# Attention and expert kernel on one core: finer groups at the start, a shorter gather lead at the head of two expert stages

## The edit

Five edits, in one diff:

1. Stage A's variances, powers and coefficients go in eight groups of four tiles, at steps that two tables give (`RAISED` for POOL, `SHIFTED` for VectorE; VectorE's variances stand at places written out in the loop). POOL's iotas stand ahead of the first power. TensorE does twelve transposes of a constant ahead of the first step (`KEEP_START`).
2. The one-hot slots are made and waited for in four quarters, and `KEEP_SLOTS` is 18 instead of 22.
3. ScalarE copies w1 one step earlier: for incidences 0 and 1 ahead of the loop, then for s + 1 at the end of step s.
4. VectorE loads its list of tiles ahead of the loop.
5. The gathers: in stage n = 0 gather j waits for j − 3 transpositions; in stage n = 1 so do gathers up to the twelfth index, and those above wait for j − 8 as before. Scatters stand behind the same gathers as before.

```diff
-GROUP_STEPS = {0: 1, 2: 2, 4: 3}
+RAISED = {0: (1,), 1: (2, 3), 2: (4,), 3: (5,), 4: (6,), 5: (7,)}
+SHIFTED = {0: (0,), 1: (1,), 2: (2, 3), 3: (4,), 4: (5,), 5: (6,), 6: (7,)}
-KEEP_SLOTS, KEEP_ROUTE, KEEP_RANK, KEEP_GATHER, KEEP_STATS = 22, 28, 8, 44, 14
-AHEAD = 8
+KEEP_SLOTS, KEEP_ROUTE, KEEP_RANK, KEEP_GATHER, KEEP_STATS, KEEP_START = 18, 28, 8, 44, 14, 12
+AHEAD, SLOW = (3, 8), 12
...
-                for s in range(-AHEAD, NT + 2):
-                    j = s + AHEAD
+                for s in range(-AHEAD[n], NT + 2):
+                    j = s + AHEAD[n]
                     if j < T:
                         after(pool, f["g"][j % G_RING], 16 * (j // G_RING))
-                        after(pool, f["T"], s)
+                        after(pool, f["T"], s if n == 0 or j > SLOW else j - AHEAD[0])
...
             pe.wait_ge(ld_c, 48)
+            keep_clock(KEEP_START, bank[7][:, 0:P])
...
-                    if c % (T // 2) == 0:
-                        pe.wait_ge(rt["slots"], 2 * n + c // (T // 2) + 1)
+                    if c % (T // 4) == 0:
+                        pe.wait_ge(rt["slots"], 4 * n + c // (T // 4) + 1)
...
+                def copy_weights(j):
+
+                    if j % LIST == 0:
+                        expert[:] = loaded(mybir.EngineType.Activation, te, j, min(LIST, NT - j), E - 1)
+                    after(act, f["y"], j - 3)
+                    act.activation(w1[j % 4][:, :], WE[:, bass.ds(expert[j % LIST], 1), 0:W1_LEN
+                                                       ].rearrange("p a w -> p (a w)"), ACT.Copy).then_inc(f["w1"], 1)
+
+                copy_weights(0)
+                copy_weights(1)
...
+                    if 1 <= s < NT - 1:
+                        copy_weights(s + 1)
...
-            per = T // 4
+            per = T // 8
...
-                if st.base in GROUP_STEPS and st.on(-1, B):
-                    variances(GROUP_STEPS[st.base])
                 if st.base == 0:
-                    coefficients(0)
-                if st.base - 2 in GROUP_STEPS and st.on(-1, B):
-                    coefficients(GROUP_STEPS[st.base - 2])
+                    variances(1)
+                for g in SHIFTED.get(st.base, ()):
+                    coefficients(g)
...
+                if st.base == 0:
+                    variances(2)
+                    variances(3)
...
+                if st.base == 1:
+                    variances(4)
...
+                if st.base in (2, 3, 4):
+                    variances(st.base + 3)
...
+                dve.wait_ge(rt["te"], n + 1)
+                tile = loaded(mybir.EngineType.DVE, ti, 0, LIST, T - 1)
                 for st in incidences(dve, 2):
-                    s = st.base + (0 if isinstance(st.turn, int) else TURN * st.turn)
-                    if (s - 2) % LIST == 0 and st.on(2, NT):
+                    s = st.base
+                    if s - 2 == LIST:
                         tile = loaded(mybir.EngineType.DVE, ti, s - 2, min(LIST, NT - (s - 2)), T - 1)
```

More of the change, by code:

```diff
@@ L406, in _ @@
             for st in steps(pool, B, 3, 7, 4, ahead=1):
-                if st.base in GROUP_STEPS and st.on(-1, B):
-                    deviations(GROUP_STEPS[st.base])
+                for g in RAISED.get(st.base, ()):
+                    deviations(g)
                 if st.on(1, B):
@@ L811, in _ @@
                     p, q = st.item(1), st.slot(1, 2)
-                    act.wait_ge(a_coef, 4 if st.base > 5 else p // 4 + 1)
+                    act.wait_ge(a_coef, 8 if st.base > 6 else p // 2 + 1)
                     after(act, tails[0]["x"], p - 1)
@@ L851, in experts_scalar @@
                 act.wait_ge(rt["te"], n + 1)
+                expert = []
+                def copy_weights(j):
[6 more added lines that the diff above has]
+                copy_weights(1)
                 for st in incidences(act, 1):
-                    s = st.base + (0 if isinstance(st.turn, int) else TURN * st.turn)
-                    if s % LIST == 0 and st.on(0, NT):
-                        expert = loaded(mybir.EngineType.Activation, te, s, min(LIST, NT - s), E - 1)
+                    s = st.base
                     if st.on(0, T):
@@ L860, in experts_scalar @@
                                        ACT.Copy).then_inc(f["xgT"], 1)
-                    if st.on(0, NT):
-                        j = st.item(0)
-                        after(act, f["y"], j - 3)
-                        act.activation(w1[st.slot(0, 4)][:, :], WE[:, bass.ds(expert[s % LIST], 1), 0:W1_LEN
-                                                                  ].rearrange("p a w -> p (a w)"), ACT.Copy).then_inc(f["w1"], 1)
                     if st.on(1, NT):
@@ L1014, in variances @@
                 cs = slice(g * per, (g + 1) * per)
-                dve.wait_ge(ld_x[g], 16)
+                dve.wait_ge(ld_x[g // 2], 16)
                 for c in range(g * per, (g + 1) * per):
@@ L1154, in route_vector @@
                                   ALU.mult).then_inc(rt["col"], 1)
-                for g in range(2):
-                    cs = slice(g * T // 2, (g + 1) * T // 2)
-                    dve.tensor_tensor(oneh_slot[:, :, cs], slot_tab[:, :, cs], place[:, cs].unsqueeze(1).to_broadcast([P, P, T // 2]),
+                for g in range(4):
+                    cs = slice(g * T // 4, (g + 1) * T // 4)
+                    dve.tensor_tensor(oneh_slot[:, :, cs], slot_tab[:, :, cs], place[:, cs].unsqueeze(1).to_broadcast([P, P, T // 4]),
                                       ALU.is_equal).then_inc(rt["slots"], 1)
```

13 lines of the change are left out of this document (6 added, 7 removed).

## The program it belongs to

```python
x = x + attn_a(layernorm(x))     # layernorm twice inside; softmax of k over tokens; context = k^T v
x = x + ffn(layernorm(x))
x = x + attn_b(layernorm(x))     # 32 best keys for each query, softmax over them
x = x + ffn(layernorm(x))

def ffn(x):                      # x: [4096, 128]
    probs = softmax(x @ Wr + br)              # 8 experts
    gate, idx = max(probs), argmax(probs)     # one expert for each token
    h1 = relu(x @ W1[idx] + b1[idx])          # 128 -> 512
    return (h1 @ W2[idx] + b2[idx]) * gate    # 512 -> 128
```

## Baseline

| | us |
|---|---|
| median of three runs | 532.79 |
| range of the three | 527.59 to 532.92 |
| profiled execution, its own time | 529.25 |
| span of its trace | 527.4 |
| TensorE busy | 439.6 (83%) |
| VectorE busy | 370.9 (70%) |
| ScalarE busy | 334.8 (63%) |
| POOL busy | 286.2 (54%) |

### Profiler output for the unedited kernel

How to read it: one execution, slowest core, us unless ns; L and a number is a source line. 1 busy time by engine, 2 the same in 40 slices (tenths; PEclk the granted TensorE clock), 3 DMA queues, 4 the chain that set the end, 5 groups by cost and what they waited for, 6 DMA issues and landing times.

```text
span 527.4 us, 11612 instructions
## 1 busy us (share of the span) xinstructions
PE 439.6 (83%) x3031; PEld 388.3 (74%) x3031; DVE 370.9 (70%) x1517; ACT 334.8 (63%) x918; POOL 286.2 (54%) x329
## 2 busy tenths in 40 slices
PE   2689997949999997899989999999679487878991
PEld 1579886849999985677767777777559486867891
DVE  5789987616666641899999999999957064443661
ACT  1458872027767635999999999999410265444660
POOL 4763442264440016998888888886201734566452
PEclk9989997788999999999999999999666889788996
DMA  8932233032331111011111211120020421212010
GB/s 240 328 111 75 62 91 72 21 100 57 101 102 41 37 37 27 10 36 38 30 32 36 55 33 30 32 52 21 21 41 12 105 56 47 60 52 72 31 37 20
DMA packets 45210, 32.42 MB, mean 61 GB/s; under 512 B 13664, under 2 KB 39648, under 8 KB 45152
## 3 DMA queue, kind: packets, MB, share of 16 engines
q1 hardware_dynamic: 40032, 19.11, 13.0%
q0 software_dynamic: 5120, 12.62, 9.3%
HBM read 19.10 MB, written 12.62 MB: 60 GB/s over the span
## 4 chain that ended last, share of the span: by engine, by line
PE 39%; DVE 29%; issue 14%; ACT 4%; POOL 3%; another core or an unknown queue 2%; DMA 1%; DVEq 1%; POOLq 0%; ACTq 0%; SPq 0%
PE bank L654 14%; PE bank L644 13%; DVE wk L1359 8%; DVE m L1356 7%; PE bank L520 2%; DVE wk L1300 2%; PE bank L635 2%; PE bank L612 2%; DVE wk L1306 1%; DVE xf L1287 1%; DVE X L1275 1%; PE bank L685 1%; DVE stat L1236 1%; DVE lg L1314 1%
## 5 line engine op out<-in xcount | busy, mean ns | idle before, releaser
L654 PE MATMUL bank<-WE,hT 128*128 x624 | 88.8, 288 | 20.6 <-DVE hT L1201 13.0
L431 POOL DMA_INDIRECT big<-rows,gidx x64 | 61.4, 959 | 68.8 <-DVE gidx L1172 26.6
L654 PEld LDWEIGHTS bank<-WE,hT 128*128 128x128 f32 x624 | 81.0, 203 | 22.9 <-issue 22.9
L644 PE MATMUL bank<-X,w 128*128 x624 | 87.9, 286 | 8.3 <-ACT X L859 5.8
L644 PEld LDWEIGHTS bank<-X,w 128*128 128x128 f32 x624 | 79.8, 200 | 11.6 <-issue 11.6
L1201 DVE TENSOR_SCALAR hT<-bank,w 128x128 f32<-128x128 f32 x156 | 47.6, 346 | 49.3 <-issue 15.6
L859 ACT ACTIVATE X<-bank 128x128 f32<-128x128 f32 x64 | 17.8, 278 | 82.2 <-PE bank L635 53.1
L685 PE MATMUL bank<-xbT,WB 128*128 128x256 f32 x224 | 56.4, 392 | 8.8 <-ACT iq L912 8.2
L872 ACT ACTIVATE hT<-bank,w 128x128 f32<-128x128 f32 x156 | 48.5, 365 | 17.4 <-PE bank L644 13.0
L864 ACT ACTIVATE w<-WE 128x644 f32 x78 | 57.3, 735 | 1.6 <-DVE big L1213 1.1
L451 POOL DMA_INDIRECT X<-x,pidx x32 | 33.1, 1034 | 45.2 <-DMA x<-big 37.4
(11 more groups left out here) (162 smaller groups left out, 994.3 us busy)
## 6 DMA issues: line engine op xcount, KB each, us to landing
WE<-w_experts SPq DMA_DIRECT2D x2, 2048.0 KB, 12.2
rows<-xf SPq DMA_DIRECT2D x32, 128.0 KB, 2.3
rows<-X SPq DMA_DIRECT2D x32, 128.0 KB, 2.8
X<-x SPq DMA_DIRECT2D x4, 512.0 KB, 6.3
x<-big SPq DMA_DIRECT2D x32, 64.0 KB, 1.5
big<-rows,gidx POOLq DMA_INDIRECT x64
WB<-w_idx SPq DMA_DIRECT2D x1, 640.0 KB, 5.4
WE<-b SPq DMA_DIRECT2D x1, 512.0 KB, 12.0
```

Of the source, the lines that this page charges most:

```text
L431: pool.indirect_dma_start(xg[:, j, :], None, rows_dram[n], bass.IndirectOffsetOnAxis(ap=gidx[:, j:j + 1], axis=0)).then_inc(f["g"][j % G_R ...
L644: mm = pe.matmul(bank[r + 2 * (k // 2)][:, k % 2 * P:(k % 2 + 1) * P], w1[st.slot(1, 4)][:, k * P:(k + 1) * P], moving, start=True, stop=True)
L654: mm = pe.matmul(bank[4 + r][:, 0:D], hT[r][:, k, :], WE[:, bass.ds(expert[(s - 2) % EXPERTS], 1), W2_AT + k * D:W2_AT + (k + 1) * D].rear ...
```

## Timing with the edit

The kernel now needs 3.4% less time.

The changed kernel takes 513.81 us (median of four runs, 511.23 to 516.41) against 532.79 us; the ratio is 0.9664, 95% interval 0.9599 to 0.9729. The forecast of 513 us is met. By the two profiled executions, on which the sum was made, the gain is 529.25 − 513.83 = 15.4 us against 16.0 forecast; the median of before lies 3.5 us above its profiled execution, which makes the difference of the medians larger. The sum came out almost right, but its term for the start was wrong by 4.3 us and its term for the second expert stage by 3 us, with opposite signs.

A forecast was written before the change was run, and what follows sets the result against it. TensorE bounds the stages' inside; their heads lose 9.24 and 9.14 us while gathers issue densely. First stage with routing −9.0, second −7.0, start 0: 529.25 − 16.0 = 513.2 us, range 505 to 525.

The forecast's parts named there:

- its term for the start: Start of the kernel, iotas first and groups of four: put at 0, between −3.5 us and +1.6 us.
- its term for the second expert stage: Second expert stage with its routing and small gains: −7.0 us, between bounds of 6.0 and 8.9 us of gain.
- The main mechanism: Heads of both expert stages: TensorE's results are announced late while gathers issue without pause; −7.7 us in the first stage.
- gathers 0 to 3 go at once, each later one waits: First stage's head: the burst of twelve gathers (15 us) becomes four (5 us); about 1.5 us of the 9.24 us loss stays.
- the head of 6 to 8 us: Sign of being right: in both heads the fourth second product starts 6 to 8 us after the first.
- The weights and the list: Expert-stage heads: copying w1 earlier gives −0.7 us per stage; loading VectorE's tile list earlier gives nothing alone.
- part of the 9.24 already: First stage's head: VectorE's list load lies within the 9.24 us loss of the first three tiles, so moving it adds nothing.
- the late end: Start: iotas begin at 7.32 us, behind POOL's empty stretch, and the start ends 1.6 us later.
- Rival A: Start: iotas come late, at 7.32 us or so, +1.6 us, all else as forecast; 515 us, chance 0.25.
- rival B: Both heads: short bursts of four and five gathers also delay TensorE's results, losing about half each gain; 521 us, chance 0.20.
- The quarters: Routing ahead of each expert stage: TensorE starts after a quarter of the one-hot slots, not half; −0.6 us per stage.
- Rival D: Expert stages: gathers land too late, TensorE waits for each tile; slower, 538 us, chance 0.05.

## Review

### Why the prediction was right, and where its steps were not

*The main mechanism held.* Dense gathers hold back the news of TensorE's results; the run that undoes the gathers' change, the one that has it alone and the spaced one show it from three sides. In the first expert stage −7.7 us were forecast for the gathers; the run with the gathers alone has 7.8 (88.28 to 80.47), the changed kernel 7.7 with all its edits, between first gather and last second product.

*But the dense run was mis-sized.* The step "gathers 0 to 3 go at once, each later one waits" counted four; seven went, because the first three transpositions follow each other within 2 us and release gathers 4 to 6 in time. What stayed of the loss in the head is 8.41 − 5.70 = 2.7 us by the chain instead of 1.5, but 1.2 of it is only the first second product coming sooner (next paragraph): with the gathers alone, also seven in a row, 6.86 − 5.70 = 1.2 us stay. So the size of the term was right although the run it was counted from was not, and that is luck. The signs that the prediction named show it: the head of 6 to 8 us came out at 8.2 and 7.8 by the timeline, and gathers wait for a transposition from the eighth on, not from the fifth. It also read VectorE and ScalarE as going on together at the end of the dense run; VectorE did (116.33 against 116.29), ScalarE 2.3 us later.

*The weights and the list gave nothing in the heads.* −0.7 us per stage were forecast for the first copy of w1. The first second product did come 1.2 and 1.0 us sooner after the first gather. But what is ready sooner then waited longer: with and without these edits the fourth second product comes 14.9 to 15.0 us after the first gather. That the end of the dense run sets this, on GpSimd's schedule, fits the rows and is not shown by a run of its own. It is the step that I had seen for VectorE's list ("part of the 9.24 already") and not for the weights.

*The start was wrong by 4.3 us.* I put 0, nearer the late end, on the ground that no row of GpSimd lies between 0.9 and 7.32 and that the page spoke for the late end; the iotas began at 1.00. The early end, −3.5, was the right one, and the true gain a little beyond it (4.3 us at the last kneg and at the first gather, 3.5 on the mean of the runs). Rival A falls. The twelve transposes, put at 0 as well, delay the first transposition of data by 1.25 us, of which nothing can be found at the last kneg. The figure of the Trainium skill ("GPSIMD Engine Reference", section 2.1, Instruction dispatch), 5.95 us for the first call into a freshly loaded kernel behind the configuration instruction, was not seen for an iota: 0.1 us lie between the two here.

*The second stage was wrong by 3 us the other way.* −7.0 us were forecast, with the small gains, and 3.95 came. I had priced the five gathers ahead of the first scatter by GpSimd's time alone (6.3 us) and named rival B, but left their effect on TensorE out of the sum: they brought a wait of 4.35 us on ScalarE, and the first scatter came 29.1 us after the first gather instead of 32.6, a gain of 3.55. The prediction had named such a wait, of 3 us or more at the five gathers, as B's sign. So B was true at this place and wrong as a whole. The run with all gathers three ahead shows that a better price would have gained little, since the alternation takes it back.

*The quarters* bring forward the first product of the second routing as computed: it starts 0.83 us after the slots' first instruction (388.26 to 389.09) instead of 1.37 (399.22 to 400.59). It can't be found in the times: from the last kneg to the first gather 27.5 us pass before and after, and the middle varies by 3 us from run to run.

*Rival D never showed.* No run with a lead of three has TensorE waiting for a gather through the stage.

That the number was met so closely owes much to chance: 4.3 us more at the start cancelled against 3.0 less in the second stage, 0.7 less for the weights and 0.6 less for the first routing; the 0.6 us lost in the untouched middle are within what that part varies in the other runs.

### What to carry to other kernels

When one engine issues many small indirect transfers in a row and other engines seem to wait for nothing that has a name, look at how dense they go, not at how early: here a lead of three with one transfer per tile beat a lead of eight, and in the first stage a scratch write between them removed the rest. A brake made of a wait counts only from the point where it is not already satisfied, so count the releases with the times at which they come, not with the loop index. And before an edit at a head is given its own gain, ask which wait ends last there: what is ready sooner only waits longer when that one is on another engine's schedule.

### What the runs showed of the hardware that was not expected

- Indirect transfers of 128 rows at one per 1.25 us hold back TensorE's results: in the heads of the changed kernel seven in a row did it, later in a stage five, and in the run with the first seven spaced four (109.74 to 113.51 us). At one per 1.50 us pauses still come; at one per 1.77 us none came in fourteen, nor in the 32 of the run with all spaced. Half the bytes per row changed little (15.3 against 15.9 us). Why it is TensorE's results that are late is open; no run here looked into it. The profile models the ends of matmuls, so it can't tell whether a product ends late or is announced late.
- A small VectorE operation (128x4) that is issued during GpSimd's iotas lasts until they are over, 4.52 us instead of 0.17; in the kernel before, four of them in a row and a maximum behind them all ended together, at 16.0 us (the earlier trace rows has the first two). Not every VectorE operation is held: in the run with the iotas behind the power four batch-norm aggregates (128x2 from 128x6) take 0.38 us at 8.84, beside the iotas, and as long without them at 8.95 in the changed kernel.
- An iota ran 0.1 us behind the configuration instruction at the start of the program, and where the iotas stood behind it, the first power ran 5.4 us behind that instruction (0.93 to 6.35), when its data came.
